# Three memsets of GpSimd moved ahead of other work, and one DVE multiply rewritten with a broadcast operand, in a two-layer gated block with attention and experts

**Trace summary.** One profiled execution on the slowest core, in us unless ns is written; L12 is line 12 of the kernel. 1 busy time (PEld: TensorE's weight loads), 2 busy tenths in 40 slices (PEclk: granted clock), 3 DMA queues, 4 the chain that ended last, 5 costly groups with the idle time before them and its releaser, 6 DMA issues.

```text
span 357.8 us, 5645 instructions
## 1 busy us (share of the span) xinstructions
PE 308.2 (86%) x1874; PEld 211.5 (59%) x1874; DVE 247.8 (69%) x614; ACT 166.8 (47%) x327; POOL 97.0 (27%) x182
## 2 busy tenths in 40 slices
PE   3899999997998879999999999698356689999980
PEld 2546788886887646666666666455142356656540
DVE  4464597889969797788988988942976334444456
ACT  2532653464333055888798887645514012222102
POOL 2524201495360121121111210110147502333313
PEclk9999999999999996999999999969556579999996
DMA  6910000029440059953103100000012132231047
GB/s 178 351 30 3 0 0 3 1 125 386 102 103 8 2 178 410 378 65 90 30 3 91 31 0 2 2 0 1 0 49 105 64 91 77 83 95 50 25 144 238
DMA packets 18921, 32.13 MB, mean 90 GB/s; under 512 B 3886, under 2 KB 14969, under 8 KB 18255
## 3 DMA queue, kind: packets, MB, share of 16 engines
q1 hardware_dynamic: 17278, 27.85, 24.8%
q0 software_dynamic: 1536, 3.68, 2.9%
q10 hardware_dynamic: 80, 0.26, 0.2%
HBM read 18.54 MB, written 9.70 MB: 79 GB/s over the span
## 4 chain that ended last, share of the span: by engine, by line
PE 67%; DVE 18%; DMA 5%; issue 4%; ACT 3%; SPq 1%; POOL 1%; POOLq 0%; DVEq 0%; ACTq 0%
PE psum L1212 12%; PE psum L1326 8%; PE psum L1311 8%; PE psum L1433 7%; PE psum L1228 5%; PE psum L1297 5%; PE psum L1450 3%; PE psum L1271 3%; DVE mx L821 3%; PE psum L1143 3%; PE psum L1449 2%; PE psum L1154 2%; PE psum L1415 2%; PE psum L1166 2%; DMA yg<-ypair 2%
## 5 line engine op out<-in xcount | busy, mean ns | idle before, releaser
L821 DVE TENSOR_REDUCE mx<-psum 128x4 f32<-128x1024 f32 x64 | 77.6, 1221 | 14.5 <-PE psum L1297 14.2
L566 ACT ACTIVATE ex<-psum 128x512 f32<-128x512 f32 x128 | 73.1, 601 | 26.4 <-PE psum L1311 25.1
L1311 PE MATMUL psum<-qT,kband 64*128 64x256 f32 x256 | 54.1, 328 | 1.7 <-ACT ex L566 1.3
L1311 PEld LDWEIGHTS psum<-qT,kband 64*128 64x128 f32 x256 | 35.6, 194 | 18.7 <-issue 10.1
L1297 PE MATMUL psum<-kband,qT 64*128 64x512 f32 x128 | 43.4, 461 | 3.3 <-DVE mx L821 2.5
L1326 PE MATMUL psum<-ex,vpack 128*32 128x256 f32 x512 | 36.0, 401 | 0.7 <-ACT ex L566 0.7
L1212 PE MATMUL psum<-xnT,wg 128*128 128x256 f32 x128 | 31.3, 388 | 2.1 <-DVE h L758 2.1
L1228 PE MATMUL psum<-wd,hs 128*128 128x256 f32 x128 | 29.9, 383 | 1.8 <-DVE x L792 1.8
L1212 PE MATMUL psum<-xnT,wu 128*128 128x256 f32 x128 | 30.2, 379 | 0.0
L1022 DVE TENSOR_TENSOR hx<-sgx,psum 128x176 f32<-128x176 f32 x24 | 8.1, 335 | 29.3 <-ACT sgx L622 29.3
L1212 PEld LDWEIGHTS psum<-xnT,wg 128*128 128x128 f32 x128 | 24.5, 195 | 6.2 <-DVE h L758 2.3
(11 more groups left out here) (171 smaller groups left out, 552.8 us busy)
## 6 DMA issues: line engine op xcount, KB each, us to landing
wx<-in_wx SPq DMA_DIRECT2D x1, 8160.0 KB, 26.4
kband<-kT SPq DMA_DIRECT2D x64, 64.0 KB, 2.0
xbuf<-zeros SPq DMA_DIRECT2D x1, 2176.0 KB, 6.6
etok<-xbuf SPq DMA_DIRECT2D x16, 136.0 KB, 2.1
ypair<-zeros SPq DMA_DIRECT2D x1, 2048.0 KB, 11.3
yg<-ypair SPq DMA_DIRECT2D x8, 256.0 KB, 4.9
x<-in_x SPq DMA_DIRECT2D x4, 256.0 KB, 4.4
wg<-in_wg SPq DMA_DIRECT2D x1, 1024.0 KB, 4.9
```

Source lines behind the costliest of these rows:

```text
L566: nc.scalar.activation(ex[:, k % 2, 2 * u + v, :, :], bank[SCORE_BANKS[u]].rearrange("p (c t) -> p c t", c=CB), ACT.Exp, scale=float(HD) * ...
L821: V.tensor_reduce(mx[:, c, hd:hd + G], psum[:, b0:b0 + 2, :].rearrange("p u (v t) -> p (u v) t", v=2), AX.X, ALU.max).then_inc(s["max_done ...
L1311: mm = M.matmul(bank[SCORE_BANKS[u]][:, S * c:S * c + S], kband[rows, b % 2, kv, v, c * P:c * P + P], qT2[rows, kv, :], start=True, stop=True)
```

**Timings so far.**

| what | value |
|---|---|
| median of 3 runs | 358.64 us |
| the profiled execution's own time | 359.63 us |
| its span in the profile | 357.8 us |
| PE busy | 308.2 us (86%), mean granted clock 0.921 |
| DVE busy | 247.8 us (69%) |
| ACT busy | 166.8 us (47%) |
| POOL busy | 97.0 us (27%) |
| chain that ended last, by engine | PE 67%, DVE 18%, DMA 5%, issue 4%, ACT 3% |

**Task.**

```python
x = x + tanh(g_xattn[0]) * softmax(norm_affine(sim))      # sim = (LN(x) @ kv) @ kv.T, kv = ctx @ W_k.T + b_k
x = x + tanh(g_ffn[0])   * (sparsify_2to4(silu(LN(x) @ w_gate) * (LN(x) @ w_up)) @ w_down)
x = x + tanh(g_xattn[1]) * grouped_attention(LN(x), ctx, ctx)   # 32 query heads, 8 key heads, head size 8
x = x + tanh(g_ffn[1])   * mixture(LN(x))                 # 16 experts, top 2 of each token, one shared expert
```

**Modification.** On GpSimd, `zeros` and `kband` are set, and `vpack` is set and filled, ahead of `scale_and_shift(2, "ln1")`; before, the last two followed the root of `sim` of batch 3. `scale_and_shift(3, "ln1")` comes behind the memset of `qpk`, and `scale_and_shift(1, "ln2")` behind the packing of the first four query pairs. On DVE, the product of `erec` and the gate is a tensor_tensor with the gate broadcast along the free axis in place of a tensor_scalar with the gate as a per-partition scalar; this holds for all four batches.

```diff
@@ gpsimd
-            scale_and_shift(2, "ln1")
-            rsqrt(3, "sim", zmv, zveps, zrstd, 1e-6)
+            pool.memset(zeros[:], 0.0).then_inc(s["zeros_set"], 1)
+            pool.memset(kband[:].bitcast(F32), 0.0).then_inc(s["band_zero"], 1)
             pool.memset(vpack[:], 0.0).then_inc(s["vpack_zero"], 1)
             pool.wait_ge(s["vpack_zero"], 1)
             for j in range(GV):
                 pool.memset(vpack[:, :, j::GV, VW * j + HD:VW * j + VW], 1.0).then_inc(s["vpack_ready"], 1)
                 pool.tensor_copy(vpack[:, :, j::GV, VW * j:VW * j + HD], cv[:, :, j::GV, :]).then_inc(s["vpack_ready"], 1)
             pool.wait_ge(s["vpack_ready"], 2 * GV)
+            scale_and_shift(2, "ln1")
+            rsqrt(3, "sim", zmv, zveps, zrstd, 1e-6)
             scale_and_shift(0, "ln2")
-            pool.memset(zeros[:], 0.0).then_inc(s["zeros_set"], 1)
-            pool.memset(kband[:].bitcast(F32), 0.0).then_inc(s["band_zero"], 1)
-            scale_and_shift(3, "ln1")
-            scale_and_shift(1, "ln2")
             pool.wait_ge(s["dram_zero"], 32)
             pool.memset(qpk[:].bitcast(F32), 0.0).then_inc(s["qpk_zero"], 1)
+            scale_and_shift(3, "ln1")
             pool.wait_ge(s["qpk_zero"], 1)
...
             for i in range(PAIRS):
                 pack_queries(i)
+                if i == 3:
+                    scale_and_shift(1, "ln2")
                 if i in (3, 4):
                     scale_and_shift(i - 1, "ln2")
@@ vector, x1_update
-                V.tensor_scalar(erec[:, sl], erec[:, sl], tg[:, 0:1], None, ALU.mult).then_inc(s["sim_rec"], 1)
+                V.tensor_tensor(erec[:, sl], erec[:, sl], tg[:, 0:1].to_broadcast([P, CB]), ALU.mult).then_inc(s["sim_rec"], 1)
```

**Effect.** The kernel now needs 1.1% less time.

The changed kernel against the kernel before has the ratio 0.9888, with a 95% interval of 0.9859 to 0.9916, about 1.1% or 4 us faster. The ratio rests on the executions of each kernel within 1.5% of its fastest, which are 9 of the 20 times of the changed kernel and 19 of the 20 of the kernel before. The times of the changed kernel lie in three groups, near 353.5, 358 and 362 us (six, seven and seven times, 352.74 to 362.68, median 358.28); those of the kernel before lie mostly between 357 and 360 us (357.12 to 362.71, median 359.09). The medians of all 20 differ by only 0.8 us.

The account below looks back on a forecast made before the run. The prediction took TensorE as nearly always busy between 30 and 117 us, so time is won only where it stops; removing its 2.1 us wait for h gave 358.6 - 2.1 = 356.5 us, range 355.0 to 358.3 us.

Parts of the forecast that it names:

- the wait that was forecast: TensorE's wait for h behind DVE's gate product of batch 3, second sublayer: 2.1 us, given back by the change.
- The reading that the form of the instruction waits for the memset: DVE's gate product of batch 3, 4.41 us, waits for GpSimd's 6.92 us memset of kband; the other three took 0.23 us.
- The step that DVE's 4.2 us would buy only 2.1 us: After batch 3's gate product: DVE loses about 4.2 us, but TensorE, the limit until 105 us, waited only 2.1 us.
- TensorE's later wait of 1.8 us, near 117 us: Second TensorE wait, after a stretch where DVE itself is the limit: 1.8 us, forecast to stay.
- The strongest rival: Moved memsets delay DVE before silu and h, or earlier query packing meets DVE: 2.1 us lost again, 358.7 us; no separate chance.
- its sum, 358.6 - 2.1 = 356.5 us: Whole kernel: 358.6 us less TensorE's removed 2.1 us wait for h gives 356.5 us.
- the change within 1% that had a chance of 0.87: Whole kernel: within 1% 0.87, faster by over 1% 0.1, slower by over 1% 0.03.

**Why the prediction came out as it did, and what it left out.**

The main cause of the gain, and the only one that the runs show, is the wait that was forecast. In the kernel before, DVE's gate product of batch 3, a tensor_scalar over two elements per partition, ran 4.41 us, until GpSimd's memset of kband ended; TensorE waited 2.1 us for `h`, the gated product that DVE made soon after it. In eight traces, one of each kernel that was run, the stretch of TensorE's work around it took 46.83 us in the three kernels where that product meets the memset, and 44.55 us (once 44.54) in the five where it doesn't: 2.3 us, the forecast 2.1 and some 0.2 us around it.

The reading that the form of the instruction waits for the memset held. With the broadcast tensor_tensor alone, and the memset left in place, the product took 0.16 us in the middle of the 6.92 us memset. With the memsets moved alone, the tensor_scalar took 0.23 us. Each of the two parts brings the whole 2.3 us, and the other is then spare. The Trainium skill, page "SBUF — State Buffer", section "Who interferes with whom", states that tensor_scalar can enter a mode of DVE that takes the port pair shared with GpSimd, of whose two users the later waits in full, and that tensor_tensor has no such mode and contends only with what GpSimd reads; the trace agrees: 4.41 us against 0.16 us beside a memset, which reads nothing. A per-partition scalar alone doesn't bring the wait: with the new form alone, the next product, a scalar_tensor_tensor that reads one, took its usual 0.88 us for two instructions beside the same memset.

The step that DVE's 4.2 us would buy only 2.1 us, since TensorE is the limit from there on, held. So did the forecast that TensorE's later wait of 1.8 us, near 117 us, would stay. The three large memsets in their new place, 34.5 to 46.8 us, held up no product or comparison of DVE; the small copies that fill `vpack` behind them, until 48.7 us, stretched one comparison from 0.42 to 0.56 us. The strongest rival was that GpSimd's query packing, now earlier, would meet DVE and cost the 2.1 us again. It did meet DVE: one comparison took 0.94 us in place of 0.69, and from the first comparison of that half to the end of its `hs` it took 6.3 us (78.64 to 84.98) against 5.2 us (87.83 to 93.05) before; TensorE had work meanwhile, and no wait came of it.

What the prediction sized wrongly is its sum, 358.6 - 2.1 = 356.5 us. It took everything outside that wait as constant. Neither measure of the outcome is near 356.5 us: the median of all times, 358.28 us, lies at the upper edge of the range of 355.0 to 358.3 us, and the ratio of 0.9888, which is 4.0 us or 354.6 us, just below its lower edge and outside the change within 1% that had a chance of 0.87. That the median falls into the range is luck, as it depends on how many of the 20 executions fell into each of three groups. Of the 4.0 us, 1.7 us lie outside the stretch around the removed wait. What moves by such amounts in the traces is TensorE's clock, in two places:

- At the start. The same products ran at 1.2 GHz until 31.3 us in the trace of before and until 21.5 us in that of after. The stretch up to the second half of batch 0 took 39.76 and 34.81 us, of which 0.7 us is a load that landed earlier. The new memsets begin only at 34.5 us, so they can't have made it. With the new form alone the stretch took 38.16 us (rise at 28.4 us), and with the move alone 35.36 us (22.2 us). As there is one trace of each kernel, it isn't shown whether this part goes with the execution alone.
- From the last attention steps to the experts. With 14 spare products at the start, the kernel before took 355.06 us and the changed one 355.17 us: the stretch around the removed wait was 2.3 us shorter, and 4.7 us were given back after the attention, where the granted clock was 0.50 from 240 to 254 us in place of 0.88. That kernel's mean granted clock was lower in all six executions, 0.886 to 0.896 against 0.901 to 0.915. With further spare products in the gaps it was the other way, 351.49 us for the changed kernel against 357.39 us. Without spare products the stretch from the last band product to the last output product took 121.5 to 122.1 us in all four traces, so in them it gives no part of the 4.0 us.

The Trainium skill, page "TensorE: Matmul & The Clock Gate", section "What's actually happening", states that the rise at the start varies from run to run of one kernel. No kernel has two traces here; the four kernels without spare products, which give TensorE the same work up to there, had it at 21.5 to 31.3 us, which fits. The same section puts the cost of the ramp below 1% of a typical span; here the later rise alone cost 4.25 us, 1.2% of 350.9 us, and the measurement decides.

What stays open: the changed kernel's 20 times lie in three groups about 4 us apart, and those of the kernel before do not. Chance of the execution alone doesn't explain that: all 48 times of the kernel before, from three sessions, are 357.12 us or more, while the changed kernel has six of 20 at 354.06 us or less, the form alone three of six at 353.86 to 354.36 us, and the move alone two of six at 353.06 and 353.53 us. This suggests that removing the wait also shifts where the clock rises and falls elsewhere, with gains and losses; it isn't shown. The traces of the form alone and of the move alone differ from the fastest only in the start and by up to 0.4 us elsewhere. No execution of the slowest group was traced, but its seven times, 361.21 to 362.68 us, have mean granted clocks of 0.899 to 0.902, and the six of the fastest group 0.910 to 0.925, so the slowest group spent longer at the lower clock after the start; of the middle group one has 0.901 too. Which stage that was isn't shown. The medians of all 20 times, 359.09 and 358.28 us, differ by 0.8 us, the ratio, which rests on the nine lowest times of the changed kernel, says 4.0 us, and the wait that the change removes, 2.3 us, lies between them; with the gaps filled, executions at equal mean clock differ by 2.0 to 3.1 us.

**What to carry to other kernels.**

Look for a tiny DVE instruction that takes microseconds and ends together with a GpSimd one; another form of the same product, or GpSimd's long work in a stretch where DVE has no such form, removes it, and one of the two is enough. Price it by the wait of the engine that sets the pace, not by the stall itself. Where TensorE's clock rises and falls within the kernel, compare stage by stage between the same two instructions, and give a range as wide as the clock's own effect on the stages the change doesn't touch. Look at all times of a kernel and not only at a ratio or a median, as they can lie in groups.

**What was not expected of the hardware.**

What a removed wait gained was paid back in one pair of traces, and more than doubled in another, by a stage 150 us later. Between the last band product and the last output product of the experts the eight traces took 119.4 to 126.3 us, and between the kernel before and the changed one with the same added products the difference went both ways: from 121.5 to 126.3 us with the 14 products at the start, from 124.5 to 119.4 us with the gaps filled. Without added products it was 0.5 us, 121.5 and 122.0 us. Each of these is one execution of each kernel.

The column of the granted clock shows 1.00 from the start of the span although the matmuls ran at half rate until 31.3 us. The kernel before, 24 to 30 us:

```profile
24.00:30.00 6.00, 6.00 (x16) 2.77 (x16) 3.58 (x10) 1.54 (x3) 4.00 (x6) 1.00 0.00 1
```

The changed kernel, the same stretch:

```profile
24.00:30.00 6.00, 6.00 (x30) 4.48 (x28) 4.38 (x14) 2.83 (x8) 4.00 (x6) 1.00 0.02 4
```

Both rows say 1.00, with 16 and 30 matmuls in the same 6.00 busy us. At the start of a trace the duration of a known product tells the clock, and the column doesn't.

The broadcast form is also a little quicker when nothing is in its way, 0.16 us against 0.23 us for two elements per partition.
